# Experts' weights in one tensor per block of rows, later weights copied to 16 bits in DRAM during the FFN, expert blocks beside channel blocks 2 to 4

**Trace summary.** How to read it: one execution, slowest core, us unless ns; L and a number is a source line. 1 busy time by engine, 2 the same in 40 slices (tenths; PEclk the granted TensorE clock), 3 DMA queues, 4 the chain that set the end, 5 groups by cost and what they waited for, 6 DMA issues and landing times.

```text
span 1818.1 us, 27884 instructions; the slowest of 8 cores (1808.0 to 1818.1 us)
## 1 busy us (share of the span) xinstructions
PE 1365.5 (75%) x7584; PEld 675.1 (37%) x7721; DVE 1121.4 (62%) x1911; ACT 1100.3 (61%) x1495; POOL 480.7 (26%) x322
## 2 busy tenths in 40 slices
PE   1266776677655799999999997326569999997566
PEld 1133333343332344555555543113233333433222
DVE  5598889888883667777777745038752333336552
ACT  3466766776764456767676754227776666668660
POOL 3122222222221233434333333110011111115445
PEclk9977778988877899999999998757879999999788
DMA  9423322334435202131323113878633434337977
GB/s 192 133 78 97 111 100 93 128 105 142 137 113 160 98 1 76 63 112 59 117 59 117 59 57 88 156 191 157 108 82 109 128 111 127 113 111 234 241 184 249
DMA packets 107189, 217.92 MB, mean 120 GB/s; under 512 B 49796, under 2 KB 57364, under 8 KB 105252
## 3 DMA queue, kind: packets, MB, share of 16 engines
q1 hardware_dynamic: 93252, 157.38, 27.1%
q0 software_dynamic: 13792, 58.77, 16.2%
HBM read 183.39 MB, written 64.49 MB: 136 GB/s over the span
## 4 chain that ended last, share of the span: by engine, by line
PE 52%; DMA 12%; DVE 10%; ACT 10%; issue 9%; POOL 2%; SPq 2%; ACTq 0%; DVEq 0%; POOLq 0%
PE pp L1659 10%; PE pp L1537 8%; PE pp L1539 8%; PE pp L1553 8%; PE pp L1460 7%; PE pp L1616 4%; PE pp L1430 3%; DMA ubuf<-wg_nat 2%; DMA xbuf<-x_scr 2%; DVE uam L958 2%; DVE qss L1012 2%; DMA oT_scr<-slg 2%; PE pp L1655 1%; DMA xbuf<-xin 1%; DMA wim<-Wifg 1%
## 5 line engine op out<-in xcount | busy, mean ns | idle before, releaser
L1279 POOL TENSOR_TENSOR ubig<-ubig,usc 128x1024 bf16<-128x1024 bf16 (+1 forms) x136 | 251.5, 1849 | 797.3 <-DVE ubig L984 785.5
L1537 PE MATMUL pp<-wgT,xqT 128*128 128x512 bf16 (+1 forms) x798 | 288.0, 369 | 2.2 <-ACT xqT L599 1.3
L1539 PE MATMUL pp<-wuT,xqT 128*128 128x512 bf16 (+1 forms) x798 | 287.2, 368 | 0.9
L1616 PE MATMUL pp<-xn1T,wim 128*128 128x512 bf16 (+1 forms) x882 | 196.8, 375 | 61.6 <-DMA wim<-Wifg 25.5
L958 DVE TENSOR_REDUCE uam<-ubuf 128x64 f32<-128x1024 f32 (+1 forms) x136 | 158.7, 1167 | 93.4 <-ACT ubuf L709 31.9
L1430 PE MATMUL pp<-ident,ubig 128*128 128x128 bf16 x1038 | 92.6, 240 | 151.9 <-POOL ubig L1279 102.5
L547 ACT ACTIVATE ubig<-ubuf 128x1024 f16<-128x1024 bf16 (+1 forms) x136 | 137.8, 1013 | 112.1 <-DVE ubuf L980 112.1
L1659 PE MATMUL pp<-weE,xbuf 128*128 x598 | 180.5, 382 | 5.3 <-issue 4.2
L1553 PE MATMUL pp<-wdT,hqT 128*128 128x512 bf16 x726 | 166.4, 381 | 1.2
L980 DVE TENSOR_TENSOR ubuf<-ubuf,uam 128x1024 f32<-128x1024 f32 (+1 forms) x136 | 158.0, 1162 | 0.1
L946 DVE TENSOR_TENSOR ubuf<-ubuf,pp 128x512 f32<-128x512 f32 x102 | 64.7, 642 | 136.1 <-ACT ubuf L702 136.1
(11 more groups left out here) (228 smaller groups left out, 2472.4 us busy)
## 6 DMA issues: line engine op xcount, KB each, us to landing
y_scr<-xbuf SPq DMA_DIRECT2D x78, 256.0 KB
xbuf<-xin SPq DMA_DIRECT2D x34, 512.0 KB, 5.6
weE<-WeE POOLq DMA_DIRECT2D x8, 2048.0 KB, 25.6
ubuf<-wg_nat SPq DMA_DIRECT2D x22, 512.0 KB, 4.7
ubuf<-wu_nat SPq DMA_DIRECT2D x22, 512.0 KB, 3.6
s_scr<-s_t SPq DMA_DIRECT2D x17, 512.0 KB, 2.8
s_b<-s_scr SPq DMA_DIRECT2D x17, 512.0 KB, 5.3
xr<-xin SPq DMA_DIRECT2D x17, 512.0 KB, 6.4
```

Source lines behind the costliest of these rows:

```text
L1279: e.tensor_tensor(out=out, in0=out, in1=each16(usc[r], nb), op=ALU.mult).then_inc(sm("u_full"), 1)
L1537: e.matmul(pp[2 * (s % GP)][:, 0:n], lhs, wgT[:, IFF * k + o:IFF * k + o + n], start=(k == 0), stop=(k == KC - 1))
L1539: ins = e.matmul(pp[2 * (s % GP) + 1][:, 0:n], lhs, wuT[:, IFF * k + o:IFF * k + o + n], start=(k == 0), stop=(k == KC - 1))
L1616: ins = e.matmul(pp[w][:, 0:gn], wim[w][:, 128 * c:128 * (c + 1)], xn1T[:, TP * c + go:TP * c + go + gn], start=(c == 0), stop=(c == KC - 1))
```

**Starting point.**

| | before |
|---|---|
| median of 3 runs | 1819.54 us (1816.29 to 1874.06) |
| profiled execution, its own time | 1819.98 us |
| span of its slowest core (6) | 1818.1 us (all cores 1808.0 to 1818.1) |
| granted clock, mean of the cores of each die | 0.893, 0.888 |
| TensorE busy | 1365.5 us (75%) |
| VectorE, ScalarE, GpSimd busy | 1121.4, 1100.3, 480.7 us |
| SyncE's queue (q1) | 157.38 MB, 27.1% of 16 engines' span |
| GpSimd's queue (q0) | 58.77 MB, 16.2% |

**Reference program.**

```python
x = L0_attn_x                                    # [2, 8192, 1024], f32
xn = layernorm(x)
s = L0_attn(xn)                                  # projections per token, L2 norms, one table of scores
g = silu(fp4_linear(silu(fp4_linear(xn, w_gate)) * fp4_linear(xn, w_up), w_down))   # 2816 wide
x = x + s * g
xn = layernorm(x)
# layer 1, first half: a gated recurrence
i, f = conv4(xn @ Wi), conv4(xn @ Wf)            # causal, depthwise
f = sigmoid(f);  i = silu(i) * (1 - f)
h_t = f_t * h_{t-1} + i_t
s = (h * rms(h) * g_norm * silu(xn @ Wg)) @ Wo
# layer 1, second half: 8 experts, the best 2 of each token
gates = softmax(xn @ WgE + bg);  top 2, normalised
out = sum over the 2 chosen e of gate_e * (xn @ We[e] + be[e])
x = x + s * silu(out)
```

**Patch.**

1. `weE8`, one tensor of 8 experts by 8 blocks of 128 rows, becomes 8 tensors, one for each block of rows, each holding that block of all experts. The offset in a tensor is now the same for all 8 matmuls of a half, so one register value is computed ahead of each matmul (its address) instead of three.
2. GpSimd copies `Wifg` and `WeE` to 16 bits in DRAM (`wim_scr`, `weE_scr`) in 16 DMAs during the FFN. SyncE's queue then loads `wim` and `weE8` from there. `weE8` is loaded in 8 DMAs: two ahead of the meeting of the engines, four right after it, two after routing.
3. The transposed input of the last four tiles goes from PSUM straight into `xn1T`, without the way over DRAM; two of the four loads of `xn1T` ahead of the meeting go behind the work on the last tiles.
4. Expert blocks stand beside m = 2, 3 and 4 (`EM0 = 2`), and three channel blocks follow them. The weights of the last have buffers of their own (`wimF`).

```diff
-    weE8 = alloc("D", "weE8", (128, NEXP * KC * D), BF16)
-    EM0, EMN = 3, 3
+    weE8 = [alloc("D", "weE8_%d" % c, (128, NEXP * D), BF16) for c in range(KC)]
+    EM0, EMN = 2, 3
...
 # SyncE, end of the FFN
-        for g in range(4):
-            xn1T_load(g)
+        def wim_load(m, w):
+            nm = "ifg"[w]
+            wt(e, nm + "_mm", (5 if w < 2 else 4) * m)
+            e.dma_start(out=wim[w][:], in_=wim_scr[128 * m:128 * (m + 1), D * w:D * (w + 1)]).then_inc(
+                sm("wim_ld_" + nm), 16)
+        def we_load(c):
+            e.dma_start(out=blocks(weE8[c][:, :], D),
+                        in_=weE_scr[:, D * c:D * (c + 1)].rearrange("(x p) n -> p x n", p=128)).then_inc(
+                            sm("weE_ld"), 16)
+        xn1T_load(0)
+        e.wait_ge(sm("wimc_st"), 16 * KC)
+        for w in range(3):
+            wim_load(0, w)
+        xn1T_load(1)
         xn1_rows(NT - 3)
-        xn1_store(NT - 3)
         e.wait_ge(sm("x1_st%d" % ((NT - 3) % 2)), 16 * ((NT - 3) // 2 + 1))
         s_load(NT - 1)
         for t in (NT - 2, NT - 1):
             x1_store(t)
             xn1_rows(t)
-            xn1_store(t)
+        xn1T_load(2)
+        xn1T_load(3)
+        e.wait_ge(sm("wec_st"), 16 * NEXP)
+        for c in range(2):
+            we_load(c)
...
         meet(e, 1)
-        xn1T_load(4)
+        for c in range(2, 6):
+            we_load(c)
+        e.wait_ge(sm("rt_done"), 1)
+        for c in range(6, KC):
+            we_load(c)
...
                 if b is not None:
                     y_half(2 * b)
                     y_half(2 * b + 1)
+                if g == 4:
+                    wim_load(m + 1, w)
...
         e.wait_ge(sm("e_mm"), 2 * NB)
+        for w in range(3):
+            e.dma_start(out=wimF[w][:], in_=wim_scr[128 * (KC - 1):128 * KC, D * w:D * (w + 1)]).then_inc(
+                sm("wimF_ld"), 16)
         w = T_MAIN * (EM0 + EMN)
-        e.dma_start(out=oT[:, 0:w], in_=oT_scr[:, :]).then_inc(sm("oT_ld"), 16)
+        e.dma_start(out=oT[:, 0:w], in_=oT_scr[:, 0:w]).then_inc(sm("oT_ld"), 16)
+        for m in range(EM0 + EMN, KC - 2):
+            for w in range(3):
+                wim_load(m + 1, w)
...
 # GpSimd, in the FFN
         for i in range(NU):
             kind, a, b = units[i]
             unit_scale(i)
+            if kind == "X" and 2 <= a < 2 + KC:
+                m = a - 2
+                e.dma_start(out=wim_scr[128 * m:128 * (m + 1), :],
+                            in_=pin["Wifg"][128 * m:128 * (m + 1), :]).then_inc(sm("wimc_st"), 16)
+            if kind == "H" and b == 1 and 1 <= a < 1 + NEXP:
+                x = a - 1
+                e.dma_start(out=weE_scr[128 * x:128 * (x + 1), :],
+                            in_=pin["WeE"][128 * x:128 * (x + 1), :]).then_inc(sm("wec_st"), 16)
...
 # TensorE, an expert block
+                    o = x + 512 * n
                     for c in range(KC):
-                        o = x + (D * c + 512 * n)
-                        ins = e.matmul(out, xsT[:, 128 * c:128 * (c + 1)], weE8[:, bass.ds(o, 512)],
+                        ins = e.matmul(out, xsT[:, 128 * c:128 * (c + 1)], weE8[c][:, bass.ds(o, 512)],
                                        start=False, stop=(c == KC - 1))
-                        for v in ((o,) if c + n > 0 else ()) + (o * 2, o * 2 + weE8_at):
-                            e.free_register(e.to_reg(v))
+                        e.free_register(e.to_reg(o * 2 + (weE8_at + 2 * NEXP * D * c)))
                     ins.then_inc(sm("e_mm"), 1)
+                    e.free_register(e.to_reg(o * 2))
```

More of the change, by code:

```diff
@@ L77, in build_program @@
     y_scr = nc.dram_tensor("y_scr", [(2 * NTM + NEXP - 1) * 128, D], F32, kind="Internal").ap()
+    wim_scr = nc.dram_tensor("wim_scr", [KC * 128, 3 * D], BF16, kind="Internal").ap()
+    weE_scr = nc.dram_tensor("weE_scr", [NEXP * 128, KC * D], BF16, kind="Internal").ap()
     oT_scr = nc.dram_tensor("oT_scr", [128, 6 * T_MAIN], BF16, kind="Internal").ap()
@@ L199, in build_program @@
     wo1 = alloc("F", "wo1", (128, KC * D), BF16)
+    wimF = [alloc("F", "wimF%d" % i, (128, D), BF16) for i in range(3)]
     free_group("F")
@@ L463, in sp_program @@
                 x1_store(t - 2)
-        xn1_store(NT - 4)
         e.wait_ge(sm("gu_mm"), 6 * NT)
@@ L485, in sp_program @@
             xn1_rows(t)
-            xn1_store(t)
-        e.wait_ge(sm("xn1_st"), 16 * NT)
+        xn1T_load(2)
[3 more added lines that the diff above has]
+            we_load(c)
+        e.wait_ge(sm("xn1_st"), 16 * (NT - 4))
         e.wait_ge(sm("xn1r_st"), 16 * NT)
@@ L579, in out @@
             elif what == "x1":
[L580 to L583, removed]
+                if i + 4 >= NT:
+                    e.wait_ge(sm("gu_mm"), 6 * NT)
+                    dst = blocks(xn1T[:, :], TP)[:, :, 128 * i:128 * (i + 1)]
+                else:
+                    wt(e, "xn1_st", 16 * i)
+                    if i >= 2:
+                        e.wait_ge(sm("tj_mm"), jn[("z", i - 1)] + 1)
+                    dst = blocks(xst[:, :])
             else:
@@ L1176, in dve_program @@
         chk()
-        inc(e.tensor_scalar(out=exp_i[:], in0=ex_f[0:1, :], scalar1=float(KC * D), scalar2=None, op0=ALU.mult))
+        inc(e.tensor_scalar(out=exp_i[:], in0=ex_f[0:1, :], scalar1=float(D), scalar2=None, op0=ALU.mult))
         inc(e.tensor_scalar(out=ohb[:], in0=ex_f[0:NEXP, :], scalar1=io_p[0:NEXP, 0:1], scalar2=None,
@@ L1292, in pool_program @@
             unit_scale(i)
+            if kind == "X" and 2 <= a < 2 + KC:
[6 more added lines that the diff above has]
+                            in_=pin["WeE"][128 * x:128 * (x + 1), :]).then_inc(sm("wec_st"), 16)
             if (kind == "X" and a >= 4) or (kind == "H" and b == 0 and a + 2 >= NT):
                 x1_out(a - 4 if kind == "X" else a - 2)
[L1296 to L1310, removed]
         x1_out(NT - 2)
-        we_load(0)
-        we_load(1)
         x1_out(NT - 1)
@@ L1337, in pool_program @@
                         channel_multiplier=-1).then_inc(sm("rt_const"), 1)
[L1338 to L1346, removed]
+        e.dma_start(out=be8[:], in_=pin["beE"][0:NEXP, :]).then_inc(sm("be_ld"), 16)
+        e.wait_ge(sm("rt_done"), 1)
         def gather(b):
@@ L1354, in gather @@
                                      sm("xs_ld%d" % (b % 2)), 16)
[L1356 to L1365, removed]
+        for b in range(NB):
+            gather(b)
         e.wait_ge(sm("e_mm"), 2 * NB)
@@ L1387, in pool_program @@
             if T == 6:
-                for w in range(3):
-                    wim_load(KC - 1, w)
                 e.dma_start(out=wo1[:], in_=pin["Wo1"][:]).then_inc(sm("wo1_ld"), 16)
@@ L1421, in tr @@
                 for c in range(KC):
-                    ins = e.matmul(zo, xst[:, 128 * c:128 * (c + 1)], wg1_sb[:, NEXP * c:NEXP * (c + 1)], start=False,
+                    x = xst[:, 128 * c:128 * (c + 1)] if i + 4 < NT else xn1T[:, TP * c + 128 * i:TP * c + 128 * (i + 1)]
+                    ins = e.matmul(zo, x, wg1_sb[:, NEXP * c:NEXP * (c + 1)], start=False,
                                    stop=(c == KC - 1))
@@ L1605, in l1_part @@
             k, (go, gn), nm = 5 * m + g, GRL[g], "ifg"[w]
+            wm = wim[w] if m + 1 < KC else wimF[w]
             if g == 0 or (w == 2 and g == 1):
-                e.wait_ge(sm("wim_ld_" + nm), 16 * (m + 1))
-            if m == 0 and w == 0:
+                if m + 1 < KC:
+                    e.wait_ge(sm("wim_ld_" + nm), 16 * (m + 1))
+                else:
+                    e.wait_ge(sm("wimF_ld"), 16 * 3)
+            if m == 0 and w == 0 and g < 4:
                 e.wait_ge(sm("xn1T_ld%d" % g), 16)
@@ L1615, in l1_part @@
             for c in range(KC):
-                ins = e.matmul(pp[w][:, 0:gn], wim[w][:, 128 * c:128 * (c + 1)],
+                ins = e.matmul(pp[w][:, 0:gn], wm[:, 128 * c:128 * (c + 1)],
                                xn1T[:, TP * c + go:TP * c + go + gn], start=(c == 0), stop=(c == KC - 1))
@@ L1645, in expert_block @@
             if b == 0:
-                e.wait_ge(sm("weE_ld"), 16 * (NEXP + 1))
+                e.wait_ge(sm("weE_ld"), 16 * KC)
+                e.wait_ge(sm("be_ld"), 16)
             with e.register() as reg:
                 e.reg_load(reg, exp_i[0:1, b:b + 1])
-                x = e.snap(reg, min_val=0, max_val=(NEXP - 1) * KC * D)
+                x = e.snap(reg, min_val=0, max_val=(NEXP - 1) * D)
                 e.wait_ge(sm("xsT_full"), b + 1)
@@ L1656, in expert_block @@
                              start=True, stop=False)
+                    o = x + 512 * n
                     for c in range(KC):
-                        o = x + (D * c + 512 * n)
-                        ins = e.matmul(out, xsT[:, 128 * c:128 * (c + 1)], weE8[:, bass.ds(o, 512)],
+                        ins = e.matmul(out, xsT[:, 128 * c:128 * (c + 1)], weE8[c][:, bass.ds(o, 512)],
```

(6 more changed lines are left out.)

**Predicted.** Three stages after the FFN, each with its own limit, were taken to lie on the chain: 1819.5 us less 42 (experts), 12 (seam) and 18 (end), plus 4 (copies) and 2 (oT stores), gives 1753.5, say 1754 us, range 1722 to 1796.

**After the run.** The edit cost 2.4% of the run time.

The kernel became slower: 1861.24 us in the median of 4 runs (1855.39 to 1868.53), against 1819.19 us before; ratio 1.0239, 95% interval 1.0191 to 1.0287. The interval lies wholly above 1, so the kernel is slower; whether by more than the 2% at which the forecast draws its line stays open. In some runs of these kernels the cores of one die show a lower granted clock and take some per cent longer; ratios leave those runs out.

The account below looks back on a forecast made before the run.

Parts of the forecast that it names:

- the 2% at which the forecast draws its line: Whole kernel: faster by over 2% was given 0.87, within 2% 0.09, slower 0.04.
- Loads have about a tile of slack: FFN: loads there were said to have about a tile of slack beside the copies, which were charged 4 us.
- the charge of 4 us for the copies: FFN: the copies of weights placed there were expected to cost 4 us.
- TensorE 99% busy, DMA engines at 0.30, so there is room: FFN: with TensorE 99% busy and DMA engines at 0.30, there was said to be room for the copies.
- The strongest way to the other side: FFN: the 16 copies' descriptors hold GpSimd 9 us each, adding 144 us against 72 saved: about 1890 us.
- The 4% that the forecast gave to a slower kernel: Whole kernel: the chance of a slower kernel, 0.04, beside 0.87 for faster by over 2%.
- Expert blocks: Expert blocks, 1352 to 1644 us: less address arithmetic ahead of each matmul saves 47 us, counted as 42.
- The seam after the FFN: After the FFN: SyncE's 18 us on one store shrinks, two 2 MB loads may block the queue: 12 us saved.
- The end: After the experts: the 24 us wait for the last wim goes, reloads beside the gathers give back 6: 18 saved.
- the sum: Whole kernel: 1819.5 - 42 - 12 - 18 + 4 + 2 = 1753.5, say 1754 us.

**Why the prediction was wrong: a load without slack met a large copy.**

The main cause of the measured slowdown (1819.19 to 1861.24 us): the copies of weights to DRAM, put into the FFN, delay the load of a tile's input, which is issued only when it is needed. In five tiles ScalarE waited some 24 us each, TensorE stood still for 91 us in all, and the FFN became 102 us longer, which outweighed all that was saved behind it. The copies alone in the old kernel cost 109 us (1928.72 against 1819.69 us); with the same copies in the changed kernel and only the input loads issued one tile earlier it took 1755.6 us, 106 us less than the changed kernel.

- **"Loads have about a tile of slack" was the step that failed**, and with it the charge of 4 us for the copies. The forecast names no row for it. A buffer is free early enough, but SyncE works through its program in order, and there the load of tile t+2 stands behind the waits for the stores of the round before. The trace of the kernel before shows what that leaves: the input load is issued at 805.24 us as the last of five in SyncE's burst, and ScalarE already waits 2.9 us a tile for it. A load that is already waited for has no slack. Beside the copies its landing went from 7.7 to 25.9 us, and the FFN lost 102 us instead of 4.
- **"TensorE 99% busy, DMA engines at 0.30, so there is room" was true and beside the point.** There was room: with the loads issued one tile earlier, TensorE ran 98% busy from 800 to 900 us at DMA share 0.95, and the FFN of the slowest core took 6.7 us more than before, not far from the 4 charged. But the share says nothing of how long one load takes behind another. The copies' packets write 22 KB in the mean; the loads' are about 4 KB (one load of 512 KB by itself, 599 to 608 us: 154 packets, 22 of them under 512 B). With the experts' copies cut into rows of 2 KB, packets of 2.3 KB in the mean, the load landed in 13.4 us and the kernel took 1797.37 us. The Trainium skill (DMA: Bandwidth & Descriptors, section "Queues, rings and completion order") says that each DMA engine takes turns between queues and drains a whole packet before it switches. The landings fit that: 25.9, 13.4 and, with no copy, 7.7 us. No run shows single turns, and the small copies also landed sooner themselves, so the size of the packets is argued as the reason and not shown.
- **The strongest way to the other side named the right culprit by the wrong mechanism.** It had the copies hold GpSimd for 9 us each, for which it names no row. GpSimd issued a copy in 0.52 us, and in the kernel before it issued each of its 2 MB weight loads in 0.54 to 0.59 us. That the price, 144 us, was of the right order (109) is luck. The 4% that the forecast gave to a slower kernel were far too low.
- **Expert blocks: right.** 42 us forecast, from the address arithmetic ahead of each matmul; 36.9 measured (292.2 to 255.3 us). With the weights' tensors and their addresses alone changed, eight expert matmuls took 1.90 us instead of 2.55, and the register operations ahead of them fell from 1833 to 741.
- **The seam after the FFN: right in kind, too small.** 12 us forecast, 29.5 measured between the last `down` and the meeting. The forecast took 18 us for a store and gave 6 back for two loads of 2 MB ahead of the meeting. Those held SyncE's queue 6.2 us (2.58 and 3.62), as feared. But in the kernel before the chain of waits had 10.97 us on the loads of xn1T ahead of the 18.46 us on the store, and the forecast counted only the store. Behind the meeting the other six weight loads held the queue for 42 us between 1276.4 and 1322.0 us. ScalarE then waited 9.9 us for a store of oT that is issued behind them, and TensorE 13.1 us for a load of `wim`. The forecast had 2 us for such stores.
- **The end: too high.** 18 us forecast, because the wait for the last `wim` goes and a channel block is only moved from before the experts to behind them. The wait did go: TensorE waited 4.5 us for `wim` behind the experts, against 21.2 before. In the slowest core, though, the part before the experts gave 39.8 us and the part behind them took 51.6 us more, a loss of 11.8 us. Core by core against the kernel before, the two parts together saved 7 to 16 us in six cores and lost 5 and 11 us in cores 0 and 1. So the loss is those cores' own: in core 1 ScalarE waited 17.6 us for one buffer and 10.3 us for issue while the gathers filled the DMA engines. Which transfer held it stays open.
- **The copies' delay apart, the sum held, in part by luck.** The changed kernel with the input loads one tile earlier took 1755.6 us where 1754 was forecast. Its slowest core saved 35.8 us in the expert blocks, 28.7 at the seam and 7.3 in the channel blocks before and behind the experts together, and lost 6.7 in the FFN. The seam's surplus (17 us) made up for what the end (11) and the expert blocks (6) fell short.

**What to carry to other kernels.**

Before background DMA is put beside a full engine, find for each load of that stage when it is issued and when it is first waited for. The DMA share gives the room, but this distance gives the slack, and an existing wait for the load, here of 3 us, means that it is zero. Issue such loads as soon as their buffer is free, ahead of waits for other work in the same in-order queue, and if large background copies cannot be kept apart from them, cut the copies into small pieces: here that won back about 64 of the 106 us that the early loads won.

**What the runs showed of the hardware.**

- A load of 512 KB took 7.7 us beside SyncE's own traffic and 25.9 us beside one copy of 2 MB (as written) from DRAM to DRAM that converts 32 to 16 bits. Issued 4.3 us ahead of the copy it took 6.7 and 8.7 us. The copy itself took 24.5 us, and the rate of GpSimd's queue per MB hardly depended on the packets (7.6 us of all engines at 22 KB, 7.0 at 2.3 KB).
- With the experts' copies in small pieces, GpSimd's queue had 7514 packets instead of 655 in the same 260 us, and GpSimd spent 4.11 us to issue eight of these DMAs.
- With the DMA engines 0.85 busy from 1268 to 1345 us, SyncE spent 2.58 to 9.83 us on issuing each of eight 2 MB loads, 48 us in all.
- Matmuls of 512 columns with three register operations ahead of each came every 0.30 to 0.32 us (eight in 2.36 to 2.55 us), and with one every 0.24 us (eight in 1.90), at a granted clock of 1.00. TensorE's busy share does not show the difference: from 1400 to 1500 us it was 97.67 us before and 97.37 after.
